# A recommender's feature crossing: steps of 64 rows with all dims, one table array, and transposes on VectorE

## The chip, the cores and the metric

The kernel runs on one core of a Trainium2 chip. The metric is the device time in microseconds of one execution; the times before are three runs.

## The reference

32 tables are looked up for each of 2048 rows, 16 numbers each; three layers cross the embedding x0 with the layer before, and a small network takes the sums over d.

```python
e = jnp.stack([tbl_0[ids[:, 0]], ..., tbl_31[ids[:, 31]]], axis=1)      # 2048 x 32 x 16
x0 = xk = e
for W in (W0, W1, W2):                                                   # 32 x {32, 64, 64} x 64
    xk = relu(einsum('bmd,bhd,mhk->bkd', x0, xk, W)); outs.append(sum(xk, axis=2))
h = concatenate([*outs, dense_ctx], axis=1)                              # 2048 x 208
h = maximum(h @ W_top1 + b_top1, 0); h = maximum(h @ W_top2 + b_top2, 0)
y = h @ W_top3
```

All of it is float32.

## The kernel before

The (row, d) pairs are columns. A step is 1024 columns, a block is 128 rows, which are two steps: step 2b holds dims 0 to 7 of block b, step 2b+1 dims 8 to 15. There are 32 steps and 16 blocks.

**Getting x0.** GpSimd gathers one field of a block with one indirect DMA (line 331), 128 rows of 64 bytes, 32 gathers to a block. TensorE transposes the block in four 128 x 128 squares against an identity (line 523; line 604 for block 0, as its groups of eight fields arrive), ScalarE copies the result from PSUM (line 426, 478 for block 0), and SyncE writes it, twice one under the other, to a scratch array in HBM (lines 222 and 270). From there each step reads `quad` (each of the 32 field rows four times, line 228) and eight tiles `rot` (line 238), shifted by 4j fields, into one of three sets of buffers.

**Layers.** A product tile is x_ps (the layer's input, copied to PSUM by ScalarE, `fill`, line 439) times one rot tile. VectorE multiplies up to two tiles at once (line 408) into `zv`, a ring of three buffers of two tiles. GpSimd takes the last tile or two of most units of layers 1 and 2 (line 344), one tile at a time into `zp`, a ring of four. TensorE contracts each tile with two groups of 64 output rows for the two halves of the columns (line 528) into one of two accumulators. ScalarE copies a finished accumulator out (`evacuate`, line 445), and its 64 rows, each four times, are loaded into `x_rep` by DMAs that SyncE issues (line 251).

**Units and their order.** A unit is (layer, step, half): layer 0 has one of 5 tiles for a step, layers 1 and 2 two of 8 tiles each. All engines go through UNITS in the same order, written out by `group_order`: (0,0), (0,1), (1,0), and then for each t (1,t+1), (0,t+2), (2,t). Below, (1,0,1) is layer 1, step 0, second half. In a unit with two pooled tiles TensorE takes product, pooled, product, pooled, product. Ahead of the last product of some units comes a piece of the network for a whole block: `top_fold01` (line 558), `top_fold2` (568), `top_h1_mm` (577, 579), `top_h2_mm` (587), `top_y_mm` (594), or TensorE's transposes of the next block (line 523). VectorE's only wait in a product is for the fill, for the rot tiles, and for a free buffer (`zv_used`).

**Queues.** SyncE's queue is written out by hand: loads of x_rep for step t+2, scratch write and indices of the next block, quad, x_rep of layer 2, rot tiles of step t+3. GpSimd issues four gathers per unit between its products.

Of the kernel before, what the change touches and what calls it, by code (L numbers as in the profile page):

```python
# [5 lines left out]
BATCH, FIELDS, DIM, HID = 2048, 32, 16, 64  # L6
P = 128
# [4 lines left out]
COLS = DIM * BLOCK  # L12
STEPS = BATCH * DIM // STEP
STEPS_PER_BLOCK = STEPS // BLOCKS
GROUP_D = BANK // BLOCK
# [11 lines left out]
RING, POOL_RING = 3, 4  # L27

EARLY, PER_UNIT = 12, 4

FIELD_GROUP = P // DIM
FIELD_GROUPS = FIELDS // FIELD_GROUP
PART = FIELDS // 2
# [18 lines left out]
UNITS = [(layer, s, g) for layer, s in GROUPS for g in range(1 if layer == 0 else HALVES)]  # L52
UNIT = {key: n for n, key in enumerate(UNITS)}


def vec_ops(layer, s, g):

    ops = [(0, 2), (2, 2), (4, 1 if layer == 0 else 2)]
    pooled = len(pool_tiles(layer, s, g))
    if layer > 0 and pooled < 2:  # L60
        ops.append((6, 2 - pooled))
    return ops


def pool_tiles(layer, s, g):

    if layer == 0 or (layer, s) == (1, 0) or (layer, s, g) == (1, 1, 0):
        return []
    if s < 2 or (g == 1 and (layer == 2 or s % 2 == 1)):
        return [ROT - 1]  # L70
    return [ROT - 2, ROT - 1]
# [12 lines left out]
POOLED = running(pool_tiles)  # L84
# [8 lines left out]
def tile_readers(s, j):  # L93

    vec, pooled = [], []
    for key in UNITS:
        if key[1] == s:
            vec += [VEC[key] + i for i, (first, tiles) in enumerate(vec_ops(*key)) if first <= j < first + tiles]
            pooled += [POOLED[key] + i for i, tile in enumerate(pool_tiles(*key)) if tile == j]
    return vec, pooled  # L100
# [21 lines left out]
def build(nc, dense_t, ids, tables, w0a, w0b, w1, w2, w_top1, b_top1, w_top2, b_top2, w_top3, out):  # L122
    F32, I32 = mybir.dt.float32, mybir.dt.int32
    ALU, ACT = mybir.AluOpType, mybir.ActivationFunctionType

    scratch = nc.dram_tensor("x0_rows", (BLOCKS, DUP, COLS), F32, kind="Internal")

    def x0_rows(block, row, column, pattern):
        return bass.AP(scratch, block * (DUP * COLS) + (row * COLS + column), pattern)

    ctx = ExitStack()
    with ctx:
# [9 lines left out]
        ident = sb("ident", [P, P])  # L142
# [10 lines left out]
        idx = [sb("idx_even", [P, FIELDS], I32), sb("idx_odd", [P, FIELDS], I32)]  # L153
        emb = [sb("emb_even", [P, FIELDS, DIM]), sb("emb_odd", [P, FIELDS, DIM])]
        x0t = [sb("x0t_even", [P, FIELD_GROUPS, BLOCK]), sb("x0t_odd", [P, FIELD_GROUPS, BLOCK])]

# [4 lines left out]
        xs = [[sb(f"x{n + 1}_sb{h}", [P, BANK]) for h in range(2)] for n in range(3)]  # L161
        zv = sb("zv", [P, RING, 2, STEP])
        zp = sb("zp", [P, POOL_RING, STEP])
# [8 lines left out]
        pt = pb("pt", [P, FIELD_GROUPS, BLOCK])  # L172
# [3 lines left out]
        ident_ready, fold_ready = sem("ident_ready"), sem("fold_ready")  # L176
        idx_in = [sem("idx_even_in"), sem("idx_odd_in")]
        first_gathered = [sem(f"first_gathered{g}") for g in range(FIELD_GROUPS)]
        first_transposed, first_x0t_ready = sem("first_transposed"), sem("first_x0t_ready")
        gathered = [sem("gathered_even"), sem("gathered_odd")]  # L180
        transposed, x0t_ready = sem("transposed"), sem("x0t_ready")
        scratch_written = [sem("scratch_even_written"), sem("scratch_odd_written")]
# [13 lines left out]
        def loads(b):  # L196

            return b // 2 + 1

        def gathers(b):  # L200

            return 16 * FIELDS * (loads(b) if b % 2 else b // 2)

        def rows_written(b):

            return 32 * loads(b) if b % 2 else 32 * (FIELD_GROUPS + b // 2)

        @block.sync
        def _(sp):
            ids_b = ids.rearrange("(n p) f -> n p f", p=BLOCK)  # L210

            def load_idx(b):
                sp.dma_start(idx[b % 2][:, :], ids_b[b, :, :]).then_inc(idx_in[b % 2], 16)

            def load_dense(b):
                sp.dma_start(top_z[b % 2][REST:REST + DIM, 1, :], dense_t[:, b * BLOCK:(b + 1) * BLOCK]
                             ).then_inc(dense_in[b % 2], 16)

            def write_scratch(b):
                sp.wait_ge(x0t_ready, b)  # L220
                for half in range(2):
                    sp.dma_start(x0_rows(b, half * FIELDS, 0, [[BLOCK, P], [FIELD_GROUP * COLS, FIELD_GROUPS], [1, BLOCK]]),
                                 x0t[b % 2][:, :, :]).then_inc(scratch_written[b % 2], 16)

            def load_quad(s):
                if s > 0:
                    sp.wait_ge(x_ps_ready, UNIT[0, s - 1, 0] + 1)
                sp.dma_start(quad[:, :], x0_rows(s // 2, 0, s % 2 * STEP, [[COLS, FIELDS], [0, SHIFT], [1, STEP]])
                             ).then_inc(quad_in, 16)

            def load_rot(s, j):
                if s >= SETS:
# [3 lines left out]
                    if pooled:  # L236
                        sp.wait_ge(zp_ready, pooled[-1] + 1)
                sp.dma_start(rot[s % SETS][:, j, :],  # L238
                             x0_rows(s // 2, SHIFT * j, s % 2 * STEP, [[COLS, FIELDS], [COLS, SHIFT], [1, STEP]])
                             ).then_inc(rot_in[s % SETS][j], 16)  # L240

            def load_x_rep(layer, s, g):

                sp.wait_ge(evacuated, GROUP[layer - 1, s] + 1)
                if s > 0:
                    pooled = len(pool_tiles(layer, s - 1, g))
                    if pooled:
                        sp.wait_ge(zp_ready, POOLED[layer, s - 1, g] + pooled)
                    sp.wait_ge(x_ps_ready, UNIT[layer, s - 1, g] + 1)
                for ab in range(2):  # L250
                    sp.dma_start(x_rep[layer - 1][:, g, ab * BANK:(ab + 1) * BANK],
                                 bass.AP(xs[layer - 1][s % 2], (HID * ab + FIELDS * g) * BANK,
                                         [[BANK, FIELDS], [0, SHIFT], [1, BANK]])
                                 ).then_inc(x_rep_in[layer - 1][g], 16)

            load_idx(0)
            load_idx(1)
# [8 lines left out]

            for g in range(FIELD_GROUPS):
                sp.wait_ge(first_x0t_ready, g + 1)
                for half in range(2):
                    sp.dma_start(x0_rows(0, half * FIELDS + g * FIELD_GROUP, 0, [[BLOCK, P], [1, BLOCK]]),  # L270
                                 x0t[0][:, g, :]).then_inc(scratch_written[0], 16)
            sp.wait_ge(scratch_written[0], rows_written(0))
            load_quad(0)
            for j in range(T0):
                load_rot(0, j)
            load_quad(1)
            for j in range(T0):
                load_rot(1, j)
            load_x_rep(1, 0, 0)
            load_x_rep(1, 0, 1)  # L280
            for j in range(T0, ROT):
                load_rot(0, j)
            load_idx(2)
            load_x_rep(1, 1, 0)
            load_x_rep(1, 1, 1)
            for j in range(T0, ROT):
                load_rot(1, j)
            write_scratch(1)
            sp.wait_ge(scratch_written[1], rows_written(1))
            load_quad(2)  # L290
            for j in range(ROT):
                load_rot(2, j)
            sp.wait_ge(gathered[1], gathers(1))
            load_idx(3)
            load_x_rep(2, 0, 0)
            load_x_rep(2, 0, 1)

            for t in range(STEPS):

                b = (t + 3) // 2  # L300
                new_block = (t + 3) % 2 == 0 and b < BLOCKS
                if t + 2 < STEPS:
                    load_x_rep(1, t + 2, 0)
                    load_x_rep(1, t + 2, 1)
                if new_block:
                    write_scratch(b)
                    if b + 2 < BLOCKS:
                        sp.wait_ge(gathered[b % 2], gathers(b))
                        load_idx(b + 2)
                if t + 3 < STEPS:  # L310
                    if new_block:
                        sp.wait_ge(scratch_written[b % 2], rows_written(b))
                    load_quad(t + 3)
                if t + 1 < STEPS:
                    load_x_rep(2, t + 1, 0)
                if t + 3 < STEPS:
                    for j in range(ROT):
                        load_rot(t + 3, j)
                if t + 1 < STEPS:
                    load_x_rep(2, t + 1, 1)  # L320
# [8 lines left out]
        def _(pool):  # L329
            def gather(b, f, done):  # L330
                nc.gpsimd.indirect_dma_start(emb[b % 2][:, f, :], None, tables[f],  # L331
                                             bass.IndirectOffsetOnAxis(ap=idx[b % 2][:, f:f + 1], axis=0)
                                             ).then_inc(done, 16)

            def product(layer, s, g, i):
                n = POOLED[layer, s, g] + i
                j = pool_tiles(layer, s, g)[i]
                if i == 0:
                    pool.wait_ge(x_rep_in[layer - 1][g], 32 * (s + 1))
                if READERS[s, j][1][0] == n:  # L340
                    pool.wait_ge(rot_in[s % SETS][j], 16 * (s // SETS + 1))
# [343 lines left out]
```

## Time and profile before

| | us |
|---|---|
| median of 3 runs | 1247.42 (1247.13 to 1248.85) |
| profiled execution | 1246.43 |
| its span on the core | 1244.6 |
| TensorE busy | 1173.0 (94%) |
| VectorE busy | 1100.1 (88%) |
| GpSimd busy | 966.7 (78%) |
| ScalarE busy | 265.1 (21%) |

Busy time counts instructions, not issue of DMAs or waits for semaphores. TensorE's matmuls are pipelined and their ends are modelled, so durations there overlap. The granted TensorE clock has a mean of 0.999 of the full one.

### The profile page before, as it was taken

The numbers are of one execution on the slowest core, as the hardware profiler recorded it, in microseconds if no ns is written. First come the engines' busy times: TensorE is split into PE (matmuls) and PEld (weight loads), VectorE is DVE, ScalarE is ACT, GpSimd is POOL, SyncE is SP. The second block draws the span as 40 slices with busy tenths as digits, with TensorE's granted clock in tenths as the row PEclk, the third lists the DMA queues.
The fourth block names the chain that finished last, engine by engine and source line by source line (L and its number), as shares of the span: only waits on it lengthen the run. The fifth ranks groups of instructions, "written<-read, shape, count | busy, mean of one in ns | idle before, by whom it ended". The sixth has DMA issues, their size and how long they took to land.

```text
span 1244.6 us, 15726 instructions
## 1 busy us (share of the span) xinstructions
PE 1173.0 (94%) x6144; PEld 595.0 (48%) x6144; DVE 1100.1 (88%) x534; ACT 265.1 (21%) x420; POOL 966.7 (78%) x721
## 2 busy tenths in 40 slices
PE   0189999999999999999999999999999999999998
PEld 0023346364554636455463645546364554636454
DVE  0199999998999999899999989999998999999993
ACT  0021222222222122222212222221222222122211
POOL 7777888888788887888888887887878888644430
PEclk9999999999999999999999999999999999999999
DMA  3587677765667776566677656677765666766410
GB/s 91 150 261 236 196 225 224 211 201 155 198 197 215 223 194 205 165 202 192 219 223 204 203 159 195 194 220 223 204 205 145 205 195 221 221 194 212 120 35 1
DMA packets 116554, 234.49 MB, mean 188 GB/s; under 512 B 20768, under 2 KB 46384, under 8 KB 116480
## 3 DMA queue, kind: packets, MB, share of 16 engines
q1 hardware_dynamic: 100064, 229.26, 56.8%
q0 software_dynamic: 16384, 4.23, 5.4%
q8 instruction: 48, 0.79, 0.3%
q14 instruction: 26, 0.21, 0.1%
q10 hardware_dynamic: 32, 0.01, 0.0%
HBM read 157.91 MB, written 8.40 MB: 134 GB/s over the span
## 4 chain that ended last, share of the span: by engine, by line
PE 87%; POOL 5%; DVE 3%; issue 2%; DMA 2%; SPq 1%; ACT 0%; ACTq 0%; POOLq 0%; DVEq 0%
PE acc L528 76%; DVE zv L408 3%; POOL emb_even L331 3%; PE top_ps L587 3%; POOL emb_odd L331 2%; PE top_ps L568 2%; PE top_ps L558 2%; PE top_ps L577 1%; PE top_ps L579 1%; DMA x_rep<-x_sb 1%; PE top_ps L594 1%; PE pt L523 1%; DMA emb_odd<-tbl,idx_odd 0%; SPq L238 0%; DMA x_rows<-x0t_odd 0%
## 5 line engine op out<-in xcount | busy, mean ns | idle before, releaser
L408 DVE TENSOR_TENSOR zv<-x_ps,rot 128x2048 f32<-128x2048 f32 (+1 forms) x533 | 1099.6, 2120 | 112.8 <-PE acc L528 61.3
L528 PE MATMUL acc<-zv,w_sb 128*64 128x512 f32 x3296 | 776.7, 594 | 3.6 <-DVE zv L408 3.4
L344 POOL TENSOR_TENSOR zp<-rot,x_rep 128x1024 f32<-128x1024 f32 x200 | 475.6, 2381 | 112.2 <-DMA x_rep<-x_sb 100.7
L528 PEld LDWEIGHTS acc<-zv,w_sb 128*64 128x64 f32 x3296 | 321.8, 137 | 362.2 <-issue 229.3
L331 POOL DMA_INDIRECT emb_even<-tbl,idx_even x256 | 244.8, 956 | 66.7 <-issue 63.7
L331 POOL DMA_INDIRECT emb_odd<-tbl,idx_odd x256 | 245.0, 957 | 65.0 <-issue 63.2
L439 ACT ACTIVATE x_ps<-x_rep 128x1024 f32<-128x1024 f32 x128 | 132.2, 1033 | 500.0 <-DVE zv L408 334.5
L528 PE MATMUL acc<-zp,w_sb 128*64 128x512 f32 x800 | 221.9, 592 | 2.0 <-POOL zp L344 2.0
L528 PE MATMUL acc<-zv,w 128*64 128x512 f32 x640 | 156.8, 607 | 16.9 <-DVE zv L408 16.9
L528 PEld LDWEIGHTS acc<-zp,w_sb 128*64 128x64 f32 x800 | 84.6, 137 | 89.5 <-issue 52.4
L445 ACT ACTIVATE x_sb<-acc 128x512 f32<-128x512 f32 x96 | 57.4, 597 | 294.8 <-PE acc L528 294.1
L528 PEld LDWEIGHTS acc<-zv,w 128*64 128x64 f32 x640 | 60.4, 139 | 83.0 <-issue 56.9
L439 ACT ACTIVATE x_ps<-quad 128x1024 f32<-128x1024 f32 x32 | 32.9, 1029 | 102.3 <-DVE zv L408 85.6
L604 PE MATMUL pt<-ident,emb_even 128*128 128x128 f32 x4 | 1.9, 469 | 42.5 <-DMA emb_even<-tbl,idx_even 42.5
L587 PEld LDWEIGHTS top_ps<-top_h,wt 128*128 128x128 f32 x256 | 29.8, 191 | 13.6 <-issue 12.2
L558 PEld LDWEIGHTS top_ps<-x_sb,fold 128*64 128x64 f32 x512 | 32.9, 136 | 5.8 <-issue 1.2
L587 PE MATMUL top_ps<-top_h,wt 128*128 128x128 f32 x256 | 32.8, 281 | 1.2 <-ACT top_h L459 1.2
L568 PEld LDWEIGHTS top_ps<-x_sb,fold 128*64 128x64 f32 x256 | 28.8, 137 | 10.5 <-issue 8.7
L558 PE MATMUL top_ps<-x_sb,fold 128*64 128x128 f32 x512 | 33.0, 273 | 0.3 <-issue 0.3
L568 PE MATMUL top_ps<-x_sb,fold 128*64 128x128 f32 x256 | 30.6, 273 | 1.6 <-ACT x_sb L445 1.6
L604 PEld LDWEIGHTS pt<-ident,emb_even 128*128 128x128 f32 x4 | 0.7, 183 | 43.3 <-DMA emb_even<-tbl,idx_even 29.1
L459 ACT ACTIVATE top_h<-top_ps,bt 128x128 f32<-128x128 f32 x64 | 18.2, 373 | 8.7 <-PE top_ps L579 8.7
(33 smaller groups left out, 155.2 us busy)
## 6 DMA issues: line engine op xcount, KB each, us to landing
rot<-x_rows SPq DMA_DIRECT2D x256, 512.0 KB, 9.2
x_rep<-x_sb SPq DMA_DIRECT2D x256, 256.0 KB, 4.9
quad<-x_rows SPq DMA_DIRECT2D x32, 512.0 KB, 5.3
emb_even<-tbl,idx_even POOLq DMA_INDIRECT x256, 2.3
emb_odd<-tbl,idx_odd POOLq DMA_INDIRECT x256
x_rows<-x0t_odd SPq DMA_DIRECT2D x16, 256.0 KB
x_rows<-x0t_even SPq DMA_DIRECT2D x14, 256.0 KB, 4.7
w_sb<-w SPq DMA_DIRECT2D x2, 512.0 KB, 5.0
```

What stands on the lines that cost most here:

```text
L331: nc.gpsimd.indirect_dma_start(emb[b % 2][:, f, :], None, tables[f], bass.IndirectOffsetOnAxis(ap=idx[b % 2][:, f:f + 1], axis=0)).then_in ...
L344: nc.gpsimd.tensor_tensor(out=zp[:, n % POOL_RING, :], in0=rot[s % SETS][:, j, :], in1=x_rep[layer - 1][:, g, :], op=ALU.mult).then_inc(zp ...
L408: nc.vector.tensor_tensor(out=zv[:, n % RING, 0:tiles, :], in0=bass.AP(x_ps[unit % 2], 0, [[STEP, P], [0, tiles], [1, STEP]]), in1=rot[s % ...
L439: nc.scalar.activation(x_ps[unit % 2][:, :], src, ACT.Copy).then_inc(x_ps_ready, 1)
L445: nc.scalar.activation(xs[layer][s % 2][:, :], acc[GROUP[layer, s] % 2][:, :], ACT.Relu).then_inc(evacuated, 1)
L459: ins = nc.scalar.activation(top_h1[:, t, :], top_ps[:, t, :], ACT.Relu, bias=bt1[:, t:t + 1])
L523: ins = nc.tensor.transpose(pt[:, g, :], by_group[:, g, :], ident[:, :])
L528: ins = nc.tensor.matmul(acc[bank][HID * ab:HID * ab + HID, :], weights, z[:, ab * BANK:(ab + 1) * BANK], start=first, stop=last)
L558: ins = nc.tensor.matmul(top_ps[HID * layer:HID * layer + HID, 0, :], fold[:, :], xs[layer][h][:, d * BLOCK:(d + 1) * BLOCK], start=(h == ...
L568: ins = nc.tensor.matmul(top_ps[0:HID, 2, :], fold[:, :], xs[2][h][:, d * BLOCK:(d + 1) * BLOCK], start=(h == 0 and d == 0), stop=(h == 1 ...
L577: nc.tensor.matmul(top_ps[:, t, :], wt1[:, 0, t * P:(t + 1) * P], top_z[c % 2][:, 0, :], start=True, stop=False)
L587: ins = nc.tensor.matmul(top_ps[:, u, :], wt2[:, t, u * P:(u + 1) * P], top_h1[:, t, :], start=(t == 0), stop=(t == TOP1 // P - 1))
```

## The change

- **Steps.** A step is now 64 rows with all 16 dims, so each step has its own gathers, transpose, scratch writes and reads. The scratch array is one per step.
- **Tables.** All tables are one array; the host gives the indices in the order of the partitions and the first row of each table, which VectorE adds once (16 columns for step 0, then 31 x 16). A gather fills 128 partitions with two fields of 64 rows; there are 16 to a step, 512 in all as before. Three emb buffers instead of two.
- **Transposes.** VectorE transposes squares of 32 x 32, 128 x 256 elements per step in one instruction, straight to SBUF, reading with a step of 8 elements. TensorE has none, ScalarE's copies of them go. The transpose of step s+1 stands behind the unit (0, s) on VectorE; those of steps 0, 1 and 2 stand before the first unit, behind (0,0) and inside (1,0,1). SyncE writes four pieces of 64 x 256 per step.
- **Order of the first units.** (0,0), (1,0,0), (0,1), (1,0,1), ...: the second and third units of the old list change places.
- **Pooled tiles.** Two of them are one GpSimd instruction, with two buffers of two tiles; TensorE takes both behind the second product.
- **x_rep loads** are issued by ScalarE.
- **Folds.** They cover both steps of a block with 128 columns in runs of 32.

```diff
+SQUARE = 32
+ROWS_HI = STEP_B // SQUARE
+DHIGH = 2
+DLOW = DIM // DHIGH
+RUN = DLOW * SQUARE
+GATHERS = STEP_B * FIELDS // P
+EMBS, X0TS = 3, 2
...
-RING, POOL_RING = 3, 4
+RING, POOL_RING = 3, 2
+FIRST_STEPS, EARLY, PER_UNIT = 3, 12, 4
...
+UNITS[1], UNITS[2] = UNITS[2], UNITS[1]
...
@@ sync
+            def write_scratch(s):
+                sp.wait_ge(x0t_ready, s + 1)
+                for hi in range(ROWS_HI):
+                    for dup in range(DUP // FIELDS):
+                        sp.dma_start(x0_rows(s, dup * FIELDS, hi * RUN, [[BANK, FIELDS * DHIGH], [1, RUN]]),
+                                     x0t[s % X0TS][hi * P // ROWS_HI:(hi + 1) * P // ROWS_HI, :]
+                                     ).then_inc(scratch_written[s % X0TS], 16)
...
+            sp.dma_start(idx[:, 0, :], ids[:, 0:GATHERS]).then_inc(idx_in, 16)
+            sp.dma_start(base[:, :], row_base).then_inc(base_in, 16)
+            sp.wait_ge(idx_in, 16)
+            sp.dma_start(idx[:, 1:STEPS, :], ids[:, GATHERS:STEPS * GATHERS]).then_inc(idx_in, 16)
...
+            for s in range(FIRST_STEPS):
+                write_scratch(s)
+                load_quad(s)
+                for j in range(ROT):
+                    load_rot(s, j)
@@ gpsimd
+            def gather(s, i):
+                if i == 0:
+                    pool.wait_ge(rows_ready, 1 if s == 0 else 2)
+                    if s >= EMBS:
+                        pool.wait_ge(x0t_ready, s - EMBS + 1)
+                nc.gpsimd.indirect_dma_start(emb[s % EMBS][:, i, :], None, tables,
+                                             bass.IndirectOffsetOnAxis(ap=idx[:, s, i:i + 1], axis=0)
+                                             ).then_inc(gathered[s % EMBS], 16)
...
-                nc.gpsimd.tensor_tensor(out=zp[:, n % POOL_RING, :], in0=rot[s % SETS][:, j, :],
-                                        in1=x_rep[layer - 1][:, g, :], op=ALU.mult).then_inc(zp_ready, 1)
+                nc.gpsimd.tensor_tensor(out=zp[:, n % POOL_RING, 0:tiles, :],
+                                        in0=rot[s % SETS][:, first:first + tiles, :],
+                                        in1=bass.AP(x_rep[layer - 1], g * STEP,
+                                                    [[HALVES * STEP, P], [0, tiles], [1, STEP]]),
+                                        op=ALU.mult).then_inc(zp_ready, 1)
@@ vector
+            def transpose(s):
+                dve.wait_ge(gathered[s % EMBS], 16 * GATHERS * (s // EMBS + 1))
+                if s >= X0TS:
+                    dve.wait_ge(scratch_written[s % X0TS], rows_written(s - X0TS))
+                nc.vector.transpose(out=x0t[s % X0TS][:, :].rearrange("p (d b) -> p d b", d=DLOW),
+                                    in_=emb[s % EMBS][:, :, :].rearrange("p f (h d) -> p d (f h)", h=DHIGH)
+                                    ).then_inc(x0t_ready, 1)
...
+                    if (layer, s, g, i) == (1, 0, 1, 0):
+                        transpose(2)
+                if (layer, s) == (0, 0):
+                    transpose(1)
+                elif layer == 0 and FIRST_STEPS <= s + 1 < STEPS:
+                    transpose(s + 1)
@@ scalar
+                if layer == 2 and g == 0 and s + 2 < STEPS:
+                    load_x_rep(1, s + 2, 0)
+                    load_x_rep(1, s + 2, 1)
+                if layer == 1 and s > 0:
+                    load_x_rep(2, s - 1, g)
@@ tensor
-                    if i >= 2 - pooled and pooled > 0 and i - 2 + pooled < pooled:
-                        pool_tile(layer, s, g, i - 2 + pooled)
-                    if (layer, s, g, i) == (1, 0, 1, 1):
-                        transpose(1)
+                    if i == 1:
+                        for k in range(len(pool_ops(layer, s, g))):
+                            pool_tiles(layer, s, g, k)
...
-                if layer == 0 and s % 2 == 1 and 3 <= s < STEPS - 1:
-                    transpose((s + 1) // 2)
```

## Rows read from the trace of the kernel before

**Rows 1.** The page: busy us, share and instructions; the chain by engine.
```profile
PE 1173.0 (94%) x6144; PEld 595.0 (48%) x6144; DVE 1100.1 (88%) x534; ACT 265.1 (21%) x420; POOL 966.7 (78%) x721
...
PE 87%; POOL 5%; DVE 3%; issue 2%; DMA 2%; SPq 1%; ACT 0%; ACTq 0%; POOLq 0%; DVEq 0%
```

**Rows 2.** Chain in order of time: start us, us, what; a block apart.
```profile
237.37 13.88 PE acc L528 x64
...
310.06 13.88 PE acc L528 x64
```

**Rows 3.** One block's window: length; PE, PEld, DVE, ACT, POOL busy; clock, DMA, GB/s.
```profile
237.37:310.06 72.69, 72.69 (x387) 37.91 (x388) 68.23 (x34) 16.40 (x26) 62.41 (x47) 1.00 0.65 197
```

**Rows 4.** Groups, VectorE by shape and GpSimd: busy us, mean ns, idle before.
```profile
L408 DVE TENSOR_TENSOR zv<-x_ps,rot 128x2048 f32<-128x2048 f32 x451 | 1005.9, 2284 | 90.8 <-DMA rot<-x_rows 46.3 <-PE acc L528 39.3 <-ACT x_ps L439 1.0
L408 DVE TENSOR_TENSOR zv<-x_ps,rot 128x1024 f32<-128x1024 f32 x82 | 99.9, 1218 | 22.1 <-PE acc L528 22.0
L414 DVE TENSOR_TENSOR w<-w,w_mirror 128x320 f32<-128x320 f32 x1 | 0.5, 491 | 13.2 <-DMA bt<-b_top 13.2
...
L344 POOL TENSOR_TENSOR zp<-rot,x_rep 128x1024 f32<-128x1024 f32 x200 | 475.6, 2381 | 112.2 <-DMA x_rep<-x_sb 100.7 <-PE acc L528 8.3
L331 POOL DMA_INDIRECT emb_odd<-tbl,idx_odd x256 | 245.0, 957 | 65.0 <-issue 63.2 <-PE acc L528 0.9
```

**Rows 5.** Timeline of the start: start us, us, instruction, [idle before it].
```profile
2.65 1.12 POOL L331 DMA_INDIRECT emb_even<-tbl,idx_even  x1 [1.18 <-DMA idx_even<-ids]
...
41.54 0.94 POOL L331 DMA_INDIRECT emb_even<-tbl,idx_even  x1 [0.30 <-issue]
...
43.90 0.48 PE L604 MATMUL pt<-ident,emb_even 128*128 128x128 f32 x1 [9.48 <-DMA emb_even<-tbl,idx_even]
...
46.74 0.60 SPq L228 DMA_DIRECT2D quad<-x_rows  x1
...
55.26 2.29 DVE L408 TENSOR_TENSOR zv<-x_ps,rot 128x2048 f32<-128x2048 f32 x1 [41.53 <-DMA rot<-x_rows]
...
64.83 0.60 ACT L445 ACTIVATE x_sb<-acc 128x512 f32<-128x512 f32 x1 [1.36 <-PE acc L528]
...
71.79 36.39 DVE L408 TENSOR_TENSOR zv<-x_ps,rot 128x2048 f32<-128x2048 f32 x17 [0.37 <-ACT x_ps L439]
```

**Rows 6.** Timeline of VectorE behind an odd step's layer 0, two products in one row.
```profile
654.76 4.49 DVE L408 TENSOR_TENSOR zv<-x_ps,rot 128x2048 f32<-128x2048 f32 x2 [0.49 <-PE acc L528]
```

**Rows 7.** Timeline of VectorE where layer 2 of step 0 begins.
```profile
112.60 10.02 DVE L408 TENSOR_TENSOR zv<-x_ps,rot 128x2048 f32<-128x2048 f32 x5 [0.60 <-ACT x_ps L439]
```

**Rows 8.** The tile pt: TensorE's transposes of even blocks, first and last start.
```profile
L523 PE MATMUL pt<-ident,emb_even x28: 272/273/330, 149.0 to 1020.1; 128*128 128x128 f32 x28
```

**Rows 9.** Timeline of TensorE around the transposes of an odd step.
```profile
653.62 2.74 PE L528 MATMUL acc<-zv,w 128*64 128x512 f32 x12
656.29 0.66 PE L523 MATMUL pt<-ident,emb_odd 128*128 128x128 f32 x4
656.88 1.08 PE L528 MATMUL acc<-zv,w 128*64 128x512 f32 x4
657.79 1.89 PE L528 MATMUL acc<-zv,w_sb 128*64 128x512 f32 x8
```

**Rows 10.** Timeline of both engines at the second product of (1, even, 0).
```profile
636.25 2.29 DVE L408 TENSOR_TENSOR zv<-x_ps,rot 128x2048 f32<-128x2048 f32 x1 [0.21 <-PE acc L528]
...
638.45 1.18 PE L528 MATMUL acc<-zp,w_sb 128*64 128x512 f32 x4
639.31 2.04 PE L528 MATMUL acc<-zv,w_sb 128*64 128x512 f32 x8
```

**Rows 11.** Timeline: x_rep loads, the refill that waits for them, its first reader.
```profile
624.00 3.41 SPq L251 DMA_DIRECT2D x_rep<-x_sb  x4
...
628.96 1.03 ACT L439 ACTIVATE x_ps<-x_rep 128x1024 f32<-128x1024 f32 x1 [4.98 <-DMA x_rep<-x_sb]
...
633.75 2.29 DVE L408 TENSOR_TENSOR zv<-x_ps,rot 128x2048 f32<-128x2048 f32 x1
```

More of the change, by code:

```diff
@@ L58, in vec_ops @@
     ops = [(0, 2), (2, 2), (4, 1 if layer == 0 else 2)]
-    pooled = len(pool_tiles(layer, s, g))
+    pooled = sum(tiles for _, tiles in pool_ops(layer, s, g))
     if layer > 0 and pooled < 2:
@@ L98, in tile_readers @@
             vec += [VEC[key] + i for i, (first, tiles) in enumerate(vec_ops(*key)) if first <= j < first + tiles]
-            pooled += [POOLED[key] + i for i, tile in enumerate(pool_tiles(*key)) if tile == j]
+            pooled += [POOLED[key] + i for i, (first, tiles) in enumerate(pool_ops(*key)) if first <= j < first + tiles]
     return vec, pooled
@@ L265, in _ @@
             load_dense(0)
[L267 to L275, printed above, removed]
@@ L335, in product @@
             def product(layer, s, g, i):
                 n = POOLED[layer, s, g] + i
-                j = pool_tiles(layer, s, g)[i]
+                first, tiles = pool_ops(layer, s, g)[i]
                 if i == 0:
                     pool.wait_ge(x_rep_in[layer - 1][g], 32 * (s + 1))
-                if READERS[s, j][1][0] == n:
-                    pool.wait_ge(rot_in[s % SETS][j], 16 * (s // SETS + 1))
+                for j in range(first, first + tiles):
+                    if READERS[s, j][1][0] == n:
+                        pool.wait_ge(rot_in[s % SETS][j], 16 * (s // SETS + 1))
@@ L358, in _ @@
-            nc.gpsimd.memset(ident[:, :], 0.0).then_inc(ident_ready, 1)
-            nc.gpsimd.memset(fold[:, :], 0.0).then_inc(fold_ready, 1)
-            pool.wait_ge(ident_ready, 1)
-            nc.gpsimd.affine_select(out=ident[:, :], in_=ident[:, :], compare_op=ALU.not_equal, fill=1.0, base=0,
-                                    pattern=[[-1, P]], channel_multiplier=1).then_inc(ident_ready, 1)
-            pool.wait_ge(idx_in[0], 16)
-            for f in range(FIELDS):
-                gather(0, f, first_gathered[f // FIELD_GROUP])
@@ new lines, in _ @@
+            for s in range(FIRST_STEPS):
+                for i in range(GATHERS):
+                    gather(s, i)
+                if s == 0:
+                    nc.gpsimd.memset(fold[:, :], 0.0).then_inc(fold_ready, 1)
+                    for n, first in enumerate((0, -HID)):
+                        pool.wait_ge(fold_ready, n + 1)
+                        nc.gpsimd.affine_select(out=fold[:, :], in_=fold[:, :], compare_op=ALU.not_equal, fill=1.0,
+                                                base=first, pattern=[[-1, HID]], channel_multiplier=1
+                                                ).then_inc(fold_ready, 1)
@@ L377, in _ @@
+            n = FIRST_STEPS * GATHERS
+            while n < FIRST_STEPS * GATHERS + EARLY:
+                gather(n // GATHERS, n % GATHERS)
                 n += 1
@@ L380, in _ @@
                     continue
[L382 to L384 removed]
+                for i in range(len(pool_ops(layer, s, g))):
                     product(layer, s, g, i)
[L386 to L393 removed]
+                for _ in range(min(PER_UNIT, STEPS * GATHERS - n)):
+                    gather(n // GATHERS, n % GATHERS)
+                    n += 1
         @block.vector
@@ L415, in _ @@
                                     op=ALU.add).then_inc(w0_ready, 1)
+            transpose(0)
             for layer, s, g in UNITS:
@@ L554, in top_fold01 @@
                 pe.wait_ge(top_read, TURN["fold01", c])
-                for h in range(2):
-                    for d in range(GROUP_D):
-                        for layer in range(2):
-                            ins = nc.tensor.matmul(top_ps[HID * layer:HID * layer + HID, 0, :], fold[:, :],
-                                                   xs[layer][h][:, d * BLOCK:(d + 1) * BLOCK],
-                                                   start=(h == 0 and d == 0), stop=(h == 1 and d == GROUP_D - 1))
+                for d in range(DLOW):
+                    for layer in range(2):
+                        ins = nc.tensor.matmul(top_ps[HID * layer:HID * layer + HID, 0, :], fold[:, :],
+                                               block_columns(layer, d), start=d == 0, stop=d == DLOW - 1)
                 ins.then_inc(top_written, 1)
@@ L565, in top_fold2 @@
                 pe.wait_ge(top_read, TURN["fold2", c])
-                for h in range(2):
-                    for d in range(GROUP_D):
-                        ins = nc.tensor.matmul(top_ps[0:HID, 2, :], fold[:, :],
-                                               xs[2][h][:, d * BLOCK:(d + 1) * BLOCK],
-                                               start=(h == 0 and d == 0), stop=(h == 1 and d == GROUP_D - 1))
+                for d in range(DLOW):
+                    ins = nc.tensor.matmul(top_ps[0:HID, 2, :], fold[:, :], block_columns(2, d),
+                                           start=d == 0, stop=d == DLOW - 1)
                 ins.then_inc(top_written, 1)
```

256 lines of the change are left out of this document (82 added, 174 removed).

## The prediction

> **What bounds the kernel now.** I read the engines' shares on the page first, then the chain of waits, then one block's window, then the start and one step order by order of time. In the shares TensorE is busy for 94% of the span and VectorE for 88%, and TensorE is 87% of the chain that ended last [rows 1]. The chain repeats itself: the same piece of 64 matmuls begins at 237.37 and at 310.06 us [rows 2], so one block of 128 rows takes 72.69 us. Inside it TensorE is busy all the time, at full clock, and VectorE for 68.23 us [rows 3]. GpSimd's 62.41 us in that row leaves out the pause of about 0.30 us behind each gather: 13 pooled tiles of 2.381 us and 32 gathers of 0.957 + 0.30 us make 71 us [rows 4]. So three engines stand within 5 us of each other: TensorE sets the pace, VectorE has 4.4 us per block to spare and GpSimd under 2.
>
> The start is another stage: until the first product at 55.26 us TensorE does nothing but four transposes [rows 5].
>
> The profiled execution took 1246.43 us for a span of 1244.6; the median of the runs is 1247.42. I work out differences and take them from the median.
>
> **The start.** Before, 32 gathers run from 2.65 us to the last one's issue at 41.54, 1.254 us apart (38.89 over 31), the last transpose begins at 43.90, the read-back of the rows is issued at 46.74 and the first product starts at 55.26 [rows 5]. After, step 0 needs 16 gathers. They begin at about 3.4 us: one more small load (0.46) and an index addition on VectorE stand ahead (fixed part below, 0.15, plus a signal). The 16th starts at 3.4 + 15 x 1.254 = 22.2, takes 0.94 and lands 1.42 later (41.54 + 0.94 to 43.90), so VectorE can transpose at 24.6. With 0.4 us for that the scratch writes start at 25.1; before, the distance from the copy's end (43.90 + 0.48 + 0.28, say 44.7) to the quad load was 2.0 us with two writes to wait for; four writes make it about 3.0. Quad load at 28.1, first product 8.5 us later as before: 36.6.
>
> From there the order of work counts. Copy-out follows the first product by 9.57 us (55.26 to 64.83), the layer-1 unit of step 0 follows that by 6.96 (to 71.79) [rows 5]: 46.2 and 53.1 us. Then VectorE runs without a gap if nothing is late: a two-tile product every 2.20 us, a one-tile one every 1.1 (their means less an overlap of 0.09, as two stand in 4.49 us) [rows 4, 6]. (1,0,0) is 4 x 2.2 = 8.8, to 61.9; (0,1) 5.6, to 67.5; (1,0,1) with a transpose inside 9.2, to 76.7; (1,1,0) 8.8, (1,1,1) 7.7, (0,2) 5.6 and a transpose 0.4, to 99.2. Before, the same point, the first product of layer 2 step 0, is at 112.60 [rows 7]. That is 13.4 us earlier. Is anything late? The gathers of step 1 end at 24.2 + 20 = 44.3 and land by 46, those of step 2 by 66, and their transposes are asked for at 45 and 70. The refill for (1,1,0) needs copy-out of (0,1) at about 70 plus the 6 us from copy-out to refill, 76, against 76.7: that is tight, and I take 1 us off. Until TensorE becomes the bound (about 175 us) three more transposes stand in VectorE's path, 1 us. Gain of the start: about 11.5 us.
>
> **TensorE's transposes go.** The first of four begins at 656.29; the tile before it would have let the next product begin at 656.20 (12 matmuls of 0.2147 from 653.62); it begins at 656.88 [rows 9]. So a block loses 0.68 us to them. Those of block 2 are at 149.0 us, before TensorE is the bound [rows 8]; blocks 3 to 15 are 13: 8.8 us if TensorE keeps all of it. It does not, because of what comes next.
>
> **VectorE gets two transposes per block, and the order on TensorE changes.** No row has a VectorE transpose. From the products, 2284 ns for 2048 elements and 1218 for 1024, comes 1.04 ns per element and 0.15 us fixed [rows 4]; 256 elements per partition then give 0.41 us, of which 0.09 overlaps. That is the lower end. The upper end, at four times the time per element, is 1.2 us; I take 0.45, as the only row of this size, 320 elements in 491 ns [rows 4], lies near the lower end. It stands behind the layer-0 unit. There VectorE is idle anyway, 0.49 us before the product at 654.76, waiting for a free buffer of its ring of three [rows 6]: a transpose up to about 0.55 us is free there.
>
> The new order costs more. In a unit with two pooled tiles TensorE did product, pooled, product, pooled, product; now it does product, product, pooled, pooled, product, so the second product is wanted 0.86 us earlier (four matmuls of 0.2147). Walk it behind the layer-0 unit of an odd step [rows 6, 9]. Without TensorE's transposes it is ready for the product that began at 657.79 at 657.11, and VectorE, held by the ring and not by TensorE's transposes, delivers it at 654.76 + 2.29 = 657.05: just in time. The next is wanted at 657.11 + 1.72 = 658.83 and is there at 659.25 (both products last to 654.76 + 4.49), plus 0.05: TensorE waits 0.47. In the (1, even, 0) unit the second product ends at 636.25 + 2.29 = 638.54; it was used at 639.31, and is now wanted at 638.45, where its pooled tile began [rows 10]: a wait of 0.14. In the other units of the block I found over 0.3 us left. Sum per block: -0.68 + 0.47 + 0.14 = -0.07, for 13 blocks -1 us. If the transpose takes longer than 0.55 us, each us more is a us per block in the odd half, and beyond 1.1 us in the even half too.
>
> The Trainium skill says, on its page "SBUF — State Buffer", section "SBUF: two separate sides", that SBUF has lines of 16 bytes and that reads which step to a new line each time pay a penalty. No row before shows such a read; the page gives no figure, and by its rule the transpose would leave the lower end towards what the second rival works out.
>
> **The rest.** x_rep loads move from SyncE to ScalarE's queue, eight per step at up to 0.85 us of issue (3.41 for four) [rows 11]. ScalarE's compute is 16.4 us of a block [rows 3], 14 us more leaves half of it free; the refill ran at 628.96 for a product at 633.75 [rows 11], so 3.7 us of cover after its 1.03. I count it at nothing; without cover a late refill stops VectorE by the excess. Between nothing and minus 1 us per block GpSimd may gain from getting x_rep a bit sooner, which TensorE doesn't feel. SyncE writes eight scratch DMAs per block for two, and waits twice instead of once; it loses the x_rep waits, in which it mostly stood. A merged pooled product is 2 x 2.381 less a fixed part, the same number of gathers follows: GpSimd stays at 70 to 71 us per block and is a step ahead, as the pooled ring keeps four tiles. Fold matmuls keep their number and columns; their reads are in pieces of 32 elements, taken at nothing, as is the end of the kernel, which is unchanged.
>
> **Sum.** 1247.4 - 11.5 - 1 = 1235 us.
>
> **Rivals.**
> - *VectorE keeps up everywhere*: the whole 0.68 us per block stays, 1247.4 - 11.5 - 8.8 = 1227. For it: the waits that I found are under half a us and hang on tenths. Against: VectorE's slack is thin in each block. Chance 0.15.
> - *The transpose is dear* (slower). Place: VectorE behind each layer-0 unit. With a duration T above 0.55, a block loses T - 0.55 in the odd half and the excess over 1.1 in the even half, and the early steps five times T - 0.45. At T = 1.2 that is 13 x (0.65 + 0.1) + 4 = 14 us, so from about 1.15 us on the gain of 12.5 is gone; at T = 2.2 it is 13 x (1.65 + 1.1) + 9 = 45, giving 1280. For it: the transpose reads elements 32 bytes apart, and no row of VectorE reads so. Against: the 320-element row. Chance 0.16.
> - *Late by little things*: GpSimd's 71 of 72.7 us, ScalarE's queue or the tight refill make each block 0.3 us longer and take 2 us of the start: 1235 + 4 + 2 = 1241. Chance 0.19.
> - *The start isn't earlier*: if gathers from one big array take longer, or each step's own scratch round trip is exposed, the lead is 5, not 11.5: 1241. It shares the chance above.
>
> **How the numbers follow.** Forecast 0.50, the rivals 0.15, 0.16, 0.19. Under 0.2% (2.5 us, what a measurement of this kernel can tell) counts as the same. Faster: 0.50 + 0.15 + 0.16 of the 0.19 and a little of the slow case below its break-even, less the forecast's own tail: 0.79. Same 0.05, slower 0.16. The range: from 1224, below the first rival, to 1252, past the break-even of the dear transpose and short of its tail. The forecast's own is 1230 to 1240.
>
> **What would show it.** First product on VectorE near 37 us and the first of layer 2 near 100: the start. Block period: 72.6 (forecast), 72.0 (first rival), 73 or more (the others). Transpose rows of VectorE at 0.4 to 0.55 us, or over 1.1. Waits of TensorE for VectorE of about half a us twice a block. ScalarE's refills waiting for x_rep no later than VectorE needs them. I am wrong if VectorE waits for ScalarE or for gathers in the steady blocks, if fold matmuls lengthen, or if the first steps show VectorE idle for over 3 us between 53 and 100 us.

## The result and the profile after

The kernel after takes 1234.22 us (median of 4 runs, 1233.03 to 1234.55) against 1248.13 for the kernel before (4 runs): ratio 0.9886, 95% interval 0.9869 to 0.9903. The forecast was 1235. The profiled execution took 1233.03 us for a span of 1231.2; before it was 1246.43 for 1244.6, so 13.4 us are to be found between the two traces.

The page after, engine shares, chain by engine, and three of its groups (busy us, mean ns, idle before):

```profile
PE 1168.0 (95%) x6080; PEld 541.3 (44%) x6080; DVE 1116.4 (91%) x568; ACT 257.4 (21%) x401; POOL 950.3 (77%) x644
...
PE 82%; DVE 11%; issue 3%; DMA 2%; POOL 1%; ACT 1%; SPq 0%; ACTq 0%; DVEq 0%
...
L338 DVE TENSOR_TENSOR zv<-x_ps,rot 128x2048 f32<-128x2048 f32 (+1 forms) x533 | 1099.1, 2119 | 70.7 <-PE acc L486 46.9
L282 POOL DMA_INDIRECT emb<-tables,idx x512 | 487.6, 952 | 142.2 <-issue 135.0
L348 DVE STREAM_TRANSPOSE x0t<-emb 128x256 f32<-128x256 f32 x32 | 20.4, 638 | 11.2 <-DMA emb<-tables,idx 11.2
```

The products cost what they did (533 in 1099 us, against 1106 in [rows 4]), a gather from the one big array too (952 ns against 957). New is the transpose of 638 ns. The start, by order of time (SPq is SyncE's queue of DMAs):

```profile
24.58 0.63 DVE L348 STREAM_TRANSPOSE x0t<-emb 128x256 f32<-128x256 f32 x1 [8.54 <-DMA emb<-tables,idx]
25.24 2.44 SPq L220 DMA_DIRECT2D x_rows<-x0t  x4
29.15 0.59 SPq L228 DMA_DIRECT2D quad<-x_rows  x1
...
36.78 2.29 DVE L338 TENSOR_TENSOR zv<-x_ps,rot 128x2048 f32<-128x2048 f32 x1 [11.57 <-DMA rot<-x_rows]
...
45.73 0.64 DVE L348 STREAM_TRANSPOSE x0t<-emb 128x256 f32<-128x256 f32 x1 [2.68 <-DMA emb<-tables,idx]
46.30 0.60 ACT L407 ACTIVATE x_sb<-acc 128x512 f32<-128x512 f32 x1 [12.26 <-PE acc L486]
...
53.65 16.67 DVE L338 TENSOR_TENSOR zv<-x_ps,rot 128x2048 f32<-128x2048 f32 x8 [7.27 <-ACT x_ps L387]
```

and where layer 2 of step 0 begins:

```profile
99.75 0.64 DVE L348 STREAM_TRANSPOSE x0t<-emb 128x256 f32<-128x256 f32 x1
100.31 9.98 DVE L338 TENSOR_TENSOR zv<-x_ps,rot 128x2048 f32<-128x2048 f32 x5
```

Against 112.60 before [rows 7] the lead is 12.3 us. Then the stage of whole blocks, the chain and one window (PE, PEld, DVE, ACT, POOL busy):

```profile
225.04 13.88 PE acc L486 x64
...
297.62 13.88 PE acc L486 x64
```

```profile
225.04:297.62 72.58, 72.41 (x382) 34.26 (x384) 69.19 (x36) 15.96 (x25) 59.69 (x40) 1.00 0.61 197
```

The period is 72.58 us against 72.69 [rows 2, 3], a gain of 0.11 per block. The piece at 310.06 before comes at 297.62 after, a lead of 12.4; with 0.11 for each of the eleven blocks behind it that makes 13.6. The last whole block gives 0.43 of it back (72.15 us before, see the experiments, and 72.58 after), and from there to the end 0.2 are won, which makes the 13.4 between the two executions. TensorE was busy for all 72.69 us of a block before; now 0.17 us are open. The place, on TensorE and on VectorE, behind the layer-0 unit of an odd step:

```profile
639.94 4.46 PE L486 MATMUL acc<-zv,w 128*64 128x512 f32 x20
644.38 1.94 PE L486 MATMUL acc<-zv,w_sb 128*64 128x512 f32 x8
646.49 1.94 PE L486 MATMUL acc<-zv,w_sb 128*64 128x512 f32 x8 [0.17 <-DVE zv L338]
```

```profile
641.37 0.64 DVE L348 STREAM_TRANSPOSE x0t<-emb 128x256 f32<-128x256 f32 x1
641.94 6.69 DVE L338 TENSOR_TENSOR zv<-x_ps,rot 128x2048 f32<-128x2048 f32 x3
```

The four transposes on TensorE are gone between the layer-0 tiles and the next unit [rows 9]. But the unit's second product begins 2.11 us after the first, not 1.72 (8 matmuls of 0.2147). Matmul ends are modelled, so only 0.17 of the 0.39 us shows as idle; starts are what to compare. The first product is late too: its layer-0 tiles fill 20 x 0.2147 = 4.29 us from 639.94, to 644.23, and it begins at 644.38. VectorE's transpose is not what delays it: it fills the time for which VectorE would otherwise stand waiting for a free buffer. From the layer-0 product to the next one are 640.23 to 641.94 us, 1.71, with a transpose between them. In the last whole block, where no transpose stands there, they are 1.72 too:

```profile
1148.29 1.22 DVE L338 TENSOR_TENSOR zv<-x_ps,rot 128x1024 f32<-128x1024 f32 x1 [1.36 <-PE acc L486]
1150.01 11.08 DVE L338 TENSOR_TENSOR zv<-x_ps,rot 128x2048 f32<-128x2048 f32 x5 [0.49 <-PE acc L486]
```

### The profile page after: what moved, and what is told of

Read it like the earlier page. It is cut to its first block, busy times and chain, and to the rows that moved or that the text cites. A ratio compares the mean times of both kernels' runs of the same rounds, so it can differ in the third digit from the quotient of the medians.

```text
span 1231.2 us, 15642 instructions
## 1 busy us (share of the span) xinstructions
PE 1168.0 (95%) x6080; PEld 541.3 (44%) x6080; DVE 1116.4 (91%) x568; ACT 257.4 (21%) x401; POOL 950.3 (77%) x644
## 4 chain that ended last, share of the span: by engine, by line
PE 82%; DVE 11%; issue 3%; DMA 2%; POOL 1%; ACT 1%; SPq 0%; ACTq 0%; DVEq 0%
PE acc L486 72%; DVE zv L338 10%; PE top_ps L550 3%; PE top_ps L532 2%; PE top_ps L524 2%; PE top_ps L540 1%; POOL emb L282 1%; PE top_ps L542 1%; DMA x_rep<-x_sb 1%; DVE x0t L348 1%; PE top_ps L557 1%; DMA rot<-x_rows 1%; DMA emb<-tables,idx 0%; ACT x_ps L387 0%; DMA x_rows<-x0t 0%
## 5 line engine op out<-in xcount | busy, mean ns | idle before, releaser
L486 PE MATMUL acc<-zv,w_sb 128*64 128x512 f32 x3296 | 762.3, 597 | 18.1 <-DVE zv L338 17.9
L282 POOL DMA_INDIRECT emb<-tables,idx x512 | 487.6, 952 | 142.2 <-issue 135.0
L296 POOL TENSOR_TENSOR zp<-rot,x_rep 128x1024 f32<-128x1024 f32 (+1 forms) x125 | 461.9, 3695 | 107.3 <-DMA x_rep<-x_sb 83.3
L486 PEld LDWEIGHTS acc<-zv,w_sb 128*64 128x64 f32 x3296 | 288.8, 137 | 420.0 <-issue 287.1
L486 PE MATMUL acc<-zp,w_sb 128*64 128x512 f32 x800 | 197.5, 592 | 0.0
L486 PE MATMUL acc<-zv,w 128*64 128x512 f32 x640 | 152.5, 601 | 39.6 <-DVE zv L338 39.6
L486 PEld LDWEIGHTS acc<-zp,w_sb 128*64 128x64 f32 x800 | 69.2, 137 | 102.4 <-issue 85.6
L550 PEld LDWEIGHTS top_ps<-top_h,wt 128*128 128x128 f32 x256 | 29.8, 191 | 13.6 <-issue 12.2
L348 DVE STREAM_TRANSPOSE x0t<-emb 128x256 f32<-128x256 f32 x32 | 20.4, 638 | 11.2 <-DMA emb<-tables,idx 11.2
L540 PE MATMUL top_ps<-top_z_odd,wt 128*128 128x128 f32 x64 | 13.2, 287 | 0.5 <-ACT top_z_odd L416 0.5
L540 PE MATMUL top_ps<-top_z_even,wt 128*128 128x128 f32 x64 | 13.2, 287 | 0.0
```

The costliest lines, as they stand in the source:

```text
L282: nc.gpsimd.indirect_dma_start(emb[s % EMBS][:, i, :], None, tables, bass.IndirectOffsetOnAxis(ap=idx[:, s, i:i + 1], axis=0)).then_inc(ga ...
L296: nc.gpsimd.tensor_tensor(out=zp[:, n % POOL_RING, 0:tiles, :], in0=rot[s % SETS][:, first:first + tiles, :], in1=bass.AP(x_rep[layer - 1] ...
L348: nc.vector.transpose(out=x0t[s % X0TS][:, :].rearrange("p (d b) -> p d b", d=DLOW), in_=emb[s % EMBS][:, :, :].rearrange("p f (h d) -> p ...
L486: ins = nc.tensor.matmul(acc[bank][HID * ab:HID * ab + HID, :], weights, z[:, ab * BANK:(ab + 1) * BANK], start=first, stop=last)
L540: nc.tensor.matmul(top_ps[:, t, :], wt1[:, 0, t * P:(t + 1) * P], top_z[c % 2][:, 0, :], start=True, stop=False)
L550: ins = nc.tensor.matmul(top_ps[:, u, :], wt2[:, t, u * P:(u + 1) * P], top_h1[:, t, :], start=(t == 0), stop=(t == TOP1 // P - 1))
```

## The experiments

Two questions: does the new order on TensorE, together with the missing transposes, eat the 0.68 us per block, or is it VectorE's extra work? And where does the start's lead come from? Changes of the block period are read from the chain, where the same piece of 64 matmuls returns once a block; these are single profiles, but within each the period repeats to 0.02 us from block to block. The exceptions are one longer block in each of two runs (72.87 with one of four transposes and the new order, 72.71 with four buffers and the old order) and the last whole block, which is told of below.

**Old order in the kernel after.**

```diff
...
-                    if i == 1:
-                        for k in range(len(pool_ops(layer, s, g))):
-                            pool_tiles(layer, s, g, k)
+                    pooled = sum(tiles for _, tiles in pool_ops(layer, s, g))
+                    if i >= 2 - pooled and pooled > 0 and i - 2 + pooled < pooled:
+                        pool_tile(layer, s, g, i - 2 + pooled)
```

> The kernel after, but TensorE takes product, pooled, product, pooled, product again (the merged pooled instruction stays). My theory: the two waits of 0.14 and 0.42 us per block that the new order makes go, a block takes 72.0 us instead of 72.58, the time is 1227 us. Rival (the order is free, VectorE's transposes are what eats the saving): the block stays at 72.6 and the time at 1234.

```profile
225.06 13.88 PE acc L486 x64
...
297.21 13.88 PE acc L486 x64
```

```profile
642.19 1.94 PE L486 MATMUL acc<-zv,w_sb 128*64 128x512 f32 x8
643.93 1.06 PE L486 MATMUL acc<-zp,w_sb 128*64 128x512 f32 x4
644.79 1.92 PE L486 MATMUL acc<-zv,w_sb 128*64 128x512 f32 x8
```

Measured: 1227.39 us (5 runs), ratio to before 0.9833 (0.9819 to 0.9846); block 72.15. In the second fence a pooled tile stands between the two products again, and the second begins 0.86 us behind it, without a wait. With VectorE's transposes all still in place, 0.43 us per block come back. So the order is the larger part of what was lost. The unit's first product still begins 4.44 us behind the start of layer 0 (637.75 to 642.19), as in the kernel after.

**The new order and the missing transposes in the kernel before, one by one and together.** The first edit is the order alone:

```diff
-                    if i >= 2 - pooled and pooled > 0 and i - 2 + pooled < pooled:
-                        pool_tile(layer, s, g, i - 2 + pooled)
+                    if i == 1:
+                        for k in range(pooled):
+                            pool_tile(layer, s, g, k)
```

> The kernel before with the new order alone: product, product, pooled, pooled, product. My theory: with TensorE's own transposes still there VectorE has 1.11 us to spare at the place of the longer wait, which swallows the 0.86, so only the 0.14 us at the (1, even, 0) unit comes: block 72.8, time 1250. Rival (the order costs its 0.6 us per block wherever it stands): block 73.3, time 1256.

The second leaves out three of the four transposes of blocks 1 to 15:

```diff
-                for g in range(FIELD_GROUPS):
-                    ins = nc.tensor.transpose(pt[:, g, :], by_group[:, g, :], ident[:, :])
+                ins = nc.tensor.transpose(pt[:, 0, :], by_group[:, 0, :], ident[:, :])
```

> The kernel before with one of the four TensorE transposes of each block (blocks 1 to 15; the other fields aren't transposed). My theory: TensorE keeps what it is relieved of, about 0.45 us per block, block 72.25, time 1241. Rival (VectorE is already the bound at that place): block 72.6, time 1247.

The third has both:

> Both edits to the kernel before: one of four TensorE transposes, and the new order. My theory: they don't add up, as the relieved TensorE reaches the early second product before VectorE: 72.69 - 0.45 + 0.14 + 0.2 = 72.6 us per block, time 1246. If they add up (order 0.14, transposes -0.45): block 72.4, time 1243.

The chains of the three, in this order:

```profile
239.80 13.88 PE acc L528 x64
...
312.53 13.88 PE acc L528 x64
```

```profile
237.38 13.88 PE acc L527 x64
...
309.74 13.88 PE acc L527 x64
```

```profile
240.49 13.88 PE acc L527 x64
...
313.07 13.88 PE acc L527 x64
```

| kernel | block | time, us | ratio to before (95%) |
|---|---|---|---|
| before | 72.69 | 1248.12 | |
| order alone | 72.73 | 1249.75 | 1.0014 (1.0005 to 1.0023) |
| one of four transposes | 72.36 | 1244.06 | 0.9964 (0.9951 to 0.9978) |
| both | 72.58 | 1247.31 | 0.9993 (0.9984 to 1.0002) |

The order alone costs 0.04 us per block, three transposes less give 0.33, and both together 0.11, not 0.29. The same order that is nearly free in one kernel costs 0.22 in the other, where TensorE comes to the early product sooner. That is the interaction that was expected, and it needs no transpose on VectorE. Two misses of size: the order alone was put at 0.14 per block, and three transposes at 0.45.

The last whole block shows the rest. No block follows whose rows would have to be transposed, so in the kernel before too it has none of TensorE's transposes. Its window (PE, PEld, DVE, ACT, POOL busy), first with the order of the kernel before and then with the order alone changed:

```profile
1109.61:1181.76 72.15, 72.15 (x383) 37.80 (x384) 68.22 (x34) 15.93 (x25) 32.73 (x14) 1.00 0.60 192
1112.60:1185.18 72.58, 72.41 (x382) 34.27 (x384) 68.21 (x34) 15.92 (x25) 32.70 (x14) 1.00 0.62 191
```

These are the periods of the kernel after with the old order (72.15) and as it is (72.58), without a single transpose on VectorE. So in the steady blocks VectorE's transposes cost nothing, taking TensorE's away is worth 0.54 us and not 0.68, and the new order then costs 0.43: 0.39 at the second product behind layer 0, and the 0.04 that it costs in the kernel before as well. The block has less work for GpSimd too (32.7 us), but that isn't what shortens it: the block before it has 49.3 instead of 62.4 and still takes 72.68. Nor is the wait of 0.15 before the first product due to the order or to VectorE's transposes, for it is there without both. From the first matmul of layer 0 to the unit's first product it is 4.44 us in this block of the kernel before, but 4.29 in the kernel after with four buffers, an experiment that follows:

```profile
1161.56 4.46 PE L528 MATMUL acc<-zv,w 128*64 128x512 f32 x20
1166.00 1.94 PE L528 MATMUL acc<-zv,w_sb 128*64 128x512 f32 x8
```

```profile
637.00 4.46 PE L486 MATMUL acc<-zv,w 128*64 128x512 f32 x20
641.29 3.60 PE L486 MATMUL acc<-zv,w_sb 128*64 128x512 f32 x16
```

TensorE is busy for all 72.15 us of the first window although 0.15 of them are a wait; as its ends are modelled, only the starts show it.

In both profiles with the new order the piece of 64 matmuls is 2.4 and 3.1 us later in the first 240 us already (239.80 and 240.49 against 237.37). VectorE with the order alone:

```profile
76.99 2.29 DVE L408 TENSOR_TENSOR zv<-x_ps,rot 128x2048 f32<-128x2048 f32 x1 [0.38 <-DMA rot<-x_rows]
80.53 33.12 DVE L408 TENSOR_TENSOR zv<-x_ps,rot 128x2048 f32<-128x2048 f32 x16 [1.25 <-DMA rot<-x_rows]
```

It waited for rot tiles at 77 and 80 us, where before it ran through from 71.79 [rows 5]. No unit up to there has two pooled tiles, so the edit changes nothing yet. I take it for how the loads of one execution arrive, and compare block periods and medians, not single spans. It may not be all: the median with the order alone is 1.6 us above the one before, and 0.04 us in each of 13 blocks explains only 0.5 of them. The rest is open.

**Four buffers in VectorE's ring.**

```diff
-RING, POOL_RING = 3, 2
+RING, POOL_RING = 4, 2
```

> The kernel after with four buffers instead of three in VectorE's ring. My theory: VectorE's lead is held by the ring alone, so with one more buffer all three waits per block (0.14, 0.15, 0.42 us) go: block 71.9, time 1225. Rival (VectorE's own work, 69.2 us of a block plus what it must wait for, is what TensorE waits for): block 72.4 or more, time 1232.

```profile
225.32 13.88 PE acc L486 x64
...
297.27 13.88 PE acc L486 x64
```

Measured: 1225.19 us, ratio 0.9814 (0.9801 to 0.9828), block 71.95. VectorE does exactly the same work, and the waits go: what held it was that it had only three buffers, not its own load. The gain over the kernel after is 0.63 us per block, 8.2 over 13, which is nearly all of the 9.0 measured. A fourth buffer was not tried in the kernel before, so how much of this it would give there is not shown. With the old order as well:

> Four buffers and the old interleaved order in the kernel after. My theory: nothing is left for the order to give, block 71.9 and 1225 as with four buffers alone. Rival (the early stage, in which VectorE is the bound, gains too): 1222.

```profile
226.29 13.88 PE acc L486 x64
...
298.24 13.88 PE acc L486 x64
```

1225.04 us, ratio 0.981 (0.9797 to 0.9824), block 71.95: nothing left for the order to give, as expected. These two are the best versions of the study; they can't be told apart.

**What VectorE's time is worth there.** Each transpose from step 3 on is done twice:

```diff
...
+                if s >= FIRST_STEPS:
+                    nc.vector.transpose(out=spare[:, :].rearrange("p (d b) -> p d b", d=DLOW),
+                                        in_=emb[s % EMBS][:, :, :].rearrange("p f (h d) -> p d (f h)", h=DHIGH))
```

> The kernel after with each VectorE transpose from step 3 on done twice (the first into an unused buffer). My theory: the odd half of a block has no room left (the next product starts when both the ring and the transpose are ready), so 0.55 us more per block, and three in the early steps: 13 x 0.55 + 1.6 = 9, time 1243, block 73.1. The even half swallows its own. Rivals: both halves pay, block 73.7, 1250; VectorE's idle time hides it, 1234.

```profile
226.95 13.88 PE acc L490 x64
...
300.01 13.88 PE acc L490 x64
```

Measured: 1241.49 us, ratio 0.9948 (0.9934 to 0.9961), block 73.06. Two more transposes per block, 1.1 us of VectorE, cost 0.48: about one of the two is paid. It is the one in the odd half, where both transposes now stand in the chain:

```profile
280.38 0.53 DVE spare L350
280.91 0.03 issue
280.94 0.61 DVE x0t L352
```

The piece of the chain that follows layer 0 in the even half takes 26.76 us, as it does in the kernel after. In the first 225 us another 1.9 are lost.

**What a transpose costs.** First with its source read one element behind the other:

```diff
-                                    in_=emb[s % EMBS][:, :, :].rearrange("p f (h d) -> p d (f h)", h=DHIGH)
+                                    in_=emb[s % EMBS][:, :, :].rearrange("p f d -> p (f d)").rearrange("p (a b) -> p a b", a=DLOW)
```

> The kernel after, but the transposes read their 256 elements one behind the other instead of 32 bytes apart (the order of fields and dims in x0 is then another). If the stride is what makes a transpose 0.638 us, it falls to about 0.41 us; if not, it stays at 0.638. The time hardly moves either way, 1234, as the ring holds the next product at that place.

Then with the 256 elements in two instructions of 128, the stride as it was:

```diff
+                for part in range(2):
+                    lo, hi = part * DLOW // 2, (part + 1) * DLOW // 2
+                    ins = nc.vector.transpose(
...
```

> The kernel after with each transpose as two instructions of 128 x 128 elements. It gives the slope: with 0.15 us fixed each takes 0.39 us; if the fixed part is 0.37 (and 1.04 ns per element), 0.50 us. Time 1236 to 1240, as VectorE has no room behind the layer-0 units of odd steps.

```profile
L348 DVE STREAM_TRANSPOSE x0t<-emb 128x256 f32<-128x256 f32 x32 | 13.9, 434 | 12.0 <-DMA emb<-tables,idx 12.0
```

```profile
L350 DVE STREAM_TRANSPOSE x0t<-emb 128x128 f32<-128x128 f32 x64 | 22.3, 386 | 11.3 <-DMA emb<-tables,idx 11.3
```

434 ns without the stride, 638 with it, 386 for half the elements with it. The slope of the strided read is (638 - 386) / 128 = 1.97 ns per element, about twice the 1.04 of the products, and the fixed part 0.13 us, near the 0.15 of the products. The slope without the stride was not measured. Single executions of 1232.63 and 1233.74 us; the block is 72.58 us in both (not shown), as the ring holds the next product there anyway. Half of the second expectation missed: the time did not rise. The two halves overlap, so that the product behind them starts 1.76 us after the layer-0 product (640.90 to 642.66) against 1.71 with one transpose, and these 0.05 us don't show in the period.

**The start.** With the old order of the first units:

```diff
-UNITS[1], UNITS[2] = UNITS[2], UNITS[1]
```

> The kernel after with the old order of the first units, (0,0), (0,1), (1,0,0), (1,0,1). My theory: VectorE must wait for step 1's own quad and tiles, so the second unit starts near 60 us instead of 53.7, and the time is 1240. Rival (the start's lead comes from the smaller steps alone): 1234.

```profile
39.93 3.42 DVE L337 TENSOR_TENSOR zv<-x_ps,rot 128x2048 f32<-128x2048 f32 x2 [0.62 <-DMA rot<-x_rows]
45.97 0.63 DVE L347 STREAM_TRANSPOSE x0t<-emb 128x256 f32<-128x256 f32 x1 [2.62 <-DMA emb<-tables,idx]
63.02 2.29 DVE L337 TENSOR_TENSOR zv<-x_ps,rot 128x2048 f32<-128x2048 f32 x1 [16.42 <-DMA rot<-x_rows]
```

Measured: 1241.72 us, ratio 0.9948 (0.9934 to 0.9961). VectorE stands for 16.4 us until step 1's tiles have made their way through scratch, where after it waited 7.3 us for x_rep (the row of 53.65). The swap is worth 7.5 us, over half of the start's gain of 12.3; the rest of the change would have given some 5. I had expected 6, with the second unit near 60 us and not at 63.0. Most of that path is the scratch array: SyncE starts step 1's writes at 46.63 and issues the quad load at 54.67, 8.0 us later, where for step 0 it is 3.9 (25.41 to 29.33). Why the writes take so long the second time is not shown.

**x_rep loads from SyncE again.** load_x_rep moves to SyncE's queue, ahead of write_scratch, between quad and rot loads, and behind them:

```diff
...
+                if t + 2 < STEPS:
+                    load_x_rep(1, t + 2, 0)
+                    load_x_rep(1, t + 2, 1)
                 if t + 3 < STEPS:
                     write_scratch(t + 3)
                     load_quad(t + 3)
+                if t + 1 < STEPS:
+                    load_x_rep(2, t + 1, 0)
...
+                if t + 1 < STEPS:
+                    load_x_rep(2, t + 1, 1)
```

> The kernel after with the x_rep loads issued by SyncE again, in the old places between its scratch, quad and rot loads. My theory: the queue is no term of the time, 1234 within 2. Rival (ScalarE's queue makes the x_rep loads arrive sooner or later where it counts): over 3 us either way, and VectorE waits for ScalarE in the first 100 us.

1234.46 us, ratio 0.9895 (0.9879 to 0.9912): the same as the kernel after. The queue is no term of the time.

## Why the prediction was right

- **The start.** Forecast: first product 36.6, copy-out 46.2, (1,0,0) at 53.1, layer 2 of step 0 at 99.2. Measured 36.78, 46.30, 53.65 and 100.31. The gathers of steps 1 and 2 were in time for their transposes where the walk said so. The lead there is 12.3 us, where 13.4 had been cut to 11.5. That the first product fits to 0.2 us is in part luck: the quad load came 1.05 us later than forecast (29.15 against 28.1), and the product 7.63 behind it instead of 8.5. Of the 2 us taken off the 13.4, the first 1.1 came; the other was put down to three transposes on the way to the steady blocks, and there nothing was lost, as the lead at 225 us is still 12.3.
- **TensorE's transposes.** 0.68 us per block was read from the trace, and the walk left all of it at the first product ("just in time"). Without them a block is 0.54 shorter, since that product then waits 0.15 for VectorE. The walk counted 2.29 us from the start of VectorE's product to the matmul that reads it; it is 2.44 (641.94 to 644.38).
- **What takes it back.** -0.07 per block was forecast, -0.11 measured, and the longer wait was at the place named. But the near hit is three errors that cancel: the gain is 0.54 for 0.68, the second product's wait 0.39 for 0.47, and the one at the (1, even, 0) unit 0.04 for 0.14 (all that the order alone adds to a block). The longer wait needs the new order, the ring of three and the relieved TensorE together. The old order gives back 0.43 us per block and the fourth buffer 0.63; with TensorE's transposes in place the order costs only 0.04.
- **The transpose.** This term was mis-sized: 0.45 us forecast, 0.638 measured, because the read steps by 32 bytes. It did not move the time, since up to about 0.55 us was free there and it takes 0.57 up to the next product (641.37 to 641.94). The Trainium skill's rule on lines of 16 bytes ("SBUF — State Buffer", section "SBUF: two separate sides") points the right way: 434 ns without the stride, 638 with it. The folds' matmuls now read runs of 128 bytes, and their mean stayed at 273 ns.
- **The sum.** 12.4 us were forecast as the gain. The medians differ by 13.9, the profiled executions by 13.4: 12.4 at the first whole block, 0.8 in the blocks and 0.2 at the end. The start is the larger miss, 0.9 us in the safe direction.
- **The slow rival.** It had about the right price: a second transpose costs 0.48 us per block, all of it in the odd half, for the 0.57 that it takes. It needed 1.15 us per transpose to win, and 0.638 is far from that.
- **The queue of x_rep and GpSimd.** Nothing, as forecast. GpSimd waits for a free pooled buffer for 22.0 us in all, probably since a unit with one pooled tile now takes a buffer of two (no run tests it). TensorE doesn't feel it.

## What to carry to other kernels

Before you take work off the engine that sets the pace, read at the same place how far ahead its supplier is, per instruction: start of the reader less end of the writer. The saving is real only up to that distance, and it is shared with every other edit that makes the reader come sooner; here two edits, one nearly free and one a gain of 0.33 us, together gave 0.11. Look, too, for a part of the run where the work is already missing, as in the last whole block here: the trace of the kernel before holds the worth of the edit there, 0.54 us and not 0.68. VectorE was idle now and then but late all the same, held by its ring; one more buffer gave 9 us in the kernel after, where taking TensorE's transposes away and changing the order had given 0.11 us per block.

## What the hardware showed

- A VectorE transpose of float32 in 32-squares takes 0.13 us fixed and 1.97 ns per element per partition when the source steps by 32 bytes, worked out from two sizes (128 and 256 elements); without a step, 434 ns for 256 elements.
- A GpSimd product of two tiles at once takes 4570 ns against 2 x 2382 for two single ones:

```profile
L296 POOL TENSOR_TENSOR zp<-rot,x_rep 128x2048 f32<-128x2048 f32 x75 | 342.8, 4570 | 97.8 <-DMA x_rep<-x_sb 83.3 <-PE acc L486 13.1
L296 POOL TENSOR_TENSOR zp<-rot,x_rep 128x1024 f32<-128x1024 f32 x50 | 119.1, 2382 | 9.6 <-PE acc L486 8.8
```
